# A four-layer graph network on one core: the loop over two graphs written out, and a new order of all steps

**Trace summary.** The page is one execution under the profiler, slowest core; times in us unless marked ns, Lnnn a source line. Parts: engine busy times, 40 slices in busy tenths (PEclk is TensorE's granted clock), DMA queues, the critical chain, the costliest instruction groups (busy, mean ns, idle before and its releaser), DMA issues.

```text
span 1429.5 us, 19563 instructions
## 1 busy us (share of the span) xinstructions
PE 1269.3 (89%) x5760; PEld 695.6 (49%) x5776; DVE 1020.0 (71%) x2377; ACT 775.0 (54%) x1489; POOL 333.9 (23%) x341
## 2 busy tenths in 40 slices
PE   2447899998999999899989989998999989998976
PEld 2333454645555553545545454555555454544443
DVE  1246687878878776877778787787878787876651
ACT  2315466575747554574756556574756656572432
POOL 4103031313214041312304131321404131310101
PEclk8666899999999999999999999999999999998889
DMA  4140505051230506032150606023050504121100
GB/s 114 39 72 2 140 2 140 8 102 47 58 84 32 118 9 141 8 73 68 43 105 8 139 8 139 9 56 84 31 118 8 139 8 105 37 61 44 38 8 7
DMA packets 65560, 87.72 MB, mean 61 GB/s; under 512 B 6608, under 2 KB 28624, under 8 KB 65488
## 3 DMA queue, kind: packets, MB, share of 16 engines
q1 hardware_dynamic: 65488, 86.94, 25.6%
HBM read 65.42 MB, written 20.97 MB: 60 GB/s over the span
## 4 chain that ended last, share of the span: by engine, by line
PE 69%; DVE 15%; issue 6%; ACT 3%; POOL 3%; DMA 2%; SPq 1%; DVEq 0%; POOLq 0%; ACTq 0%
PE p_out L1062 9%; PE p_exp L1050 8%; PE p_max L1041 7%; PE p_conv L1188 6%; PE p_conv L1220 5%; PE p_f L1138 5%; DVE maxes L639 5%; PE p_out L1220 4%; PE p_conv L1189 4%; PE p_conv L1190 4%; PE p_out L1213 4%; PE p_f L1130 2%; DMA k_st<-k_dram 2%; PE p_exp L1033 2%; DVE f_stat L622 1%
## 5 line engine op out<-in xcount | busy, mean ns | idle before, releaser
L639 DVE TENSOR_REDUCE maxes<-p_max 128x1 f32<-128x512 f32 x512 | 328.9, 685 | 152.8 <-PE p_max L1041 149.3
L878 ACT ACTIVATE pr<-p_exp 128x512 f32<-128x512 f32 x512 | 278.0, 595 | 161.9 <-PE p_exp L1050 148.1
L657 DVE SCALAR_TENSOR_TENSOR pr<-adj_T,pr 128x1024 f32<-128x1024 f32 x256 | 306.6, 1229 | 34.7 <-ACT pr L878 34.0
L1041 PE MATMUL p_max<-k_st,q_st 48*128 48x512 f32 x512 | 171.9, 509 | 62.6 <-DVE maxes L639 38.3
L1062 PE MATMUL p_out<-pr,vals 128*32 128x512 f32 x1024 | 177.6, 607 | 1.1 <-DVE pr L657 1.1
L1050 PE MATMUL p_exp<-q_st,k_st 50*128 50x512 f32 x512 | 148.8, 508 | 5.5 <-ACT pr L878 5.5
L1041 PEld LDWEIGHTS p_max<-k_st,q_st 48*128 48x128 f32 x512 | 71.2, 192 | 156.2 <-DVE maxes L639 97.1
L546 POOL TENSOR_SCALAR f_var<-f_mom 128x4 f32<-128x4 f32 x64 | 37.7, 589 | 466.3 <-DVE f_mom L626 466.3
L1188 PE MATMUL p_conv<-conv_h,w_conv2h 128*128 128x512 f32 x272 | 141.1, 519 | 1.8 <-DVE conv_l L786 0.5
L546 POOL TENSOR_SCALAR t_var<-t_mom 128x4 f32<-128x4 f32 x16 | 7.2, 452 | 529.8 <-DVE t_mom L626 529.8
L1050 PEld LDWEIGHTS p_exp<-q_st,k_st 50*128 50x128 f32 x512 | 60.9, 187 | 134.6 <-ACT pr L878 68.3
(11 more groups left out here) (171 smaller groups left out, 1911.2 us busy)
## 6 DMA issues: line engine op xcount, KB each, us to landing
adj_T<-adj_t SPq DMA_DIRECT2D x16, 1024.0 KB, 5.4
mask_T<-adj_t SPq DMA_DIRECT2D x16, 1024.0 KB, 7.7
q_st<-q_dram SPq DMA_DIRECT2D x96, 128.0 KB, 4.2
k_st<-k_dram SPq DMA_DIRECT2D x96, 128.0 KB, 6.8
q_dram<-q_part SPq DMA_DIRECT2D x32, 256.0 KB, 2.1
k_dram<-k_part SPq DMA_DIRECT2D x32, 256.0 KB, 2.2
x_in<-x SPq DMA_DIRECT2D x16, 256.0 KB, 7.2
out<-x SPq DMA_DIRECT2D x16, 256.0 KB, 2.3
```

The costliest lines, as they stand in the source:

```text
L639: dve.tensor_reduce(maxes[:, pair // 2, e, pair % 2, qb:qb + 1], p_max[:, e, :], AX.X, ALU.max).then_inc(s_mx, 1)
L657: dve.scalar_tensor_tensor(out=pr[:, r, :, :], in0=adj_T[:, att.par, t, :].unsqueeze(1).to_broadcast([P, 2, N]), scalar=ADJ_EPS, in1=pr[:, ...
L878: act.activation(pr[:, k % RING, b, :], p_exp[:, b, :], ACT.Exp).then_inc(s_e, 1)
L1041: pe.matmul(p_max[:, e, :], q_st[rows_, att.par, pair, qb * P:qb * P + P], k_st[rows_, att.par, pair, :], start=True, stop=True).then_inc( ...
```

**Timings so far.**

| what | value |
|---|---|
| median of 3 runs | 1431.29 us |
| the profiled execution: time, span | 1431.31 us, 1429.5 us |
| TensorE busy | 1269.3 us (89%) |
| VectorE busy | 1020.0 us (71%) |
| ScalarE busy | 775.0 us (54%) |
| GpSimd busy | 333.9 us (23%) |
| chain of waits, by engine | PE 69%, DVE 15%, issue 6% |
| mean granted TensorE clock | 0.936 |

**Reference program.**

```python
h = jnp.maximum(_layernorm(x), 0.0)
x = x + prelu(adj @ (h @ W) + bias)                        # layer 0, adj is [16, 512, 512]
h = jnp.maximum(_layernorm(x), 0.0)
xn = layernorm(h) * gamma + beta
L = eye - s_out[:, :, None] * adj * s_in[:, None, :]       # s_* = rsqrt of column and row sums
x = x + softplus(xn @ W_self + (L @ xn) @ W_neigh)         # layer 1
h = jnp.maximum(_layernorm(x), 0.0)
scores = q @ k.T / sqrt(16) + log(adj + 1e-6)              # layer 2, 8 heads of 16
x = x + (softmax(scores) @ v) @ Wo.T + bo
h = jnp.maximum(_layernorm(x), 0.0)
c = relu(bn1(conv1(h)))
x_conv = relu(bn2(conv17(c)) + h)                          # layer 3
A = exp(-dist(s, s)) * adj                                 # s = h @ w_se.T + b_se
x_nmp = A @ relu(h @ w_msg.T + b_msg)
x = x + gru(concat([x_conv, x_nmp]), h)
```

**Change tried.** All 20 iterations are written out, so every semaphore value is a constant. Every step has a new slot, and several steps of the tail's last part now stand in other places within the following iteration (a slot of 100 or more is the slot less 100 of the next iteration). The steps themselves, their operands, buffers and semaphores are the same.

```diff
--- before.py
+++ after.py
@@ -41,46 +41,36 @@
 NPAR = 17
 
 SLOTS = 100
+DEPTH = 5
 MAXES = 16
 EXPS = 16
 RING = 6
 SLOT = dict(
-
-    stats0=75, rstd0=77, shift0=84, relu0=94,
-
-    turn0=0, hT0=12, seq=14, seqcopy=15, gcn=25, neg=25, x1=27, degpow=48, degrs=48, stats1=29, rstd1=31,
-    shift1=32, relu1=34, stats2=36, rstd2=38, scale2=43, turn2=44, xnT=46, uv=48, vcopy=49, uscale=51,
-    softin=60, soft=65, x2=67, x2b=79, stats3=69, rstd3=71, shift3=72, relu3=74, turn3=75, hT3=76, qk=79,
-    qkcopy=81, qsplit=82, ksplit=87, v=90, vcopy3=95,
-
-    turnM0=37, splitM0=41, turnM1=64, splitM1=66, outcopy0=86, outcopy1=99,
-
-    outT=2, norm=4, turnY=8, yT=8, proj=13, x3=14, stats4=16, rstd4=18, shift4=19, relu4=22, turn4=23, hT4=24,
-    conv1=27, conv1relu=28, convsplit=31, emb=32, msg=46, parts=39, turnE=40, copyE=42, nmpT=68, xconv=88,
-    xrelu=89, grur=106, gater=99, gruz=95, gatez=98, gruh=109, gateh=110, grun=112, nin=113, nact=114,
-    new=119, back=120, x4=122,
+    stats0=75, rstd0=61, shift0=96, relu0=93, turn0=0, hT0=6, seq=6, seqcopy=34, gcn=22, neg=36, x1=22,
+    degpow=20, degrs=58, stats1=22, rstd1=4, shift1=32, relu1=47, stats2=47, rstd2=14, scale2=15, turn2=43,
+    xnT=48, uv=46, vcopy=52, uscale=51, softin=68, soft=63, x2=71, x2b=73, stats3=71, rstd3=57, shift3=73,
+    relu3=73, turn3=74, hT3=75, qk=78, qkcopy=81, qsplit=85, ksplit=87, v=89, vcopy3=97, turnM0=38, splitM0=53,
+    turnM1=63, splitM1=72, outcopy0=85, outcopy1=98, outT=0, norm=15, turnY=2, yT=30, proj=5, x3=17, stats4=18,
+    rstd4=0, shift4=19, relu4=35, turn4=19, hT4=36, conv1=27, conv1relu=36, convsplit=28, emb=38, msg=49,
+    parts=48, turnE=38, copyE=47, nmpT=67, xconv=92, xrelu=88, grur=101, gater=130, gruz=94, gatez=127,
+    gruh=103, gateh=131, grun=104, nin=117, nact=132, new=118, back=116, x4=119,
 )
 
 STEPS = dict(
-
-    max=(1, 3, 7, 10, 15, 21, 24, 31, 41, 44, 45, 49, 52, 56, 58, 61),
-    take=(2, 5, 8, 11, 21, 23, 30, 34, 43, 45, 47, 50, 53, 56, 59, 62),
-
-    scores=(51, 55, 57, 59, 64, 69, 71, 73, 77, 82, 83, 85, 87, 89, 91, 96),
-    exp=(52, 55, 58, 60, 68, 70, 72, 75, 78, 82, 84, 86, 88, 91, 92, 97),
-    probs=(54, 64, 71, 73, 77, 78, 80, 84, 86, 87, 90, 91, 93, 94, 96, 98),
-    use=(70, 73, 74, 81, 82, 82, 84, 85, 88, 88, 97, 97, 98, 98, 99, 99),
-
-    agg=(17, 18, 19, 23),
-    lap=(52, 54, 56, 58),
-    colsum=(11, 12, 16, 17),
-
-    conv2=(33, 34, 34, 35, 36, 37, 41, 50, 60, 61, 68, 72, 72, 76, 80, 86, 86),
-
-    dist=(42, 46),
-    near=(44, 48),
-    mask=(45, 49, 51, 53),
-    nmp=(63, 65, 66, 67),
+    max=(0, 1, 2, 4, 7, 17, 20, 36, 39, 43, 45, 47, 51, 52, 54, 58),
+    take=(0, 15, 17, 17, 19, 20, 23, 44, 54, 57, 58, 59, 61, 62, 66, 71),
+    scores=(47, 53, 54, 56, 58, 64, 69, 72, 75, 79, 81, 83, 90, 92, 95, 98),
+    exp=(53, 59, 60, 61, 66, 68, 72, 74, 81, 82, 83, 84, 87, 96, 96, 98),
+    probs=(65, 70, 71, 73, 74, 75, 78, 91, 93, 94, 96, 96, 97, 98, 98, 98),
+    use=(68, 68, 71, 71, 79, 80, 81, 81, 90, 91, 98, 98, 98, 98, 98, 98),
+    agg=(7, 7, 10, 17),
+    lap=(51, 51, 53, 54),
+    colsum=(31, 33, 34, 35),
+    conv2=(36, 36, 36, 36, 36, 37, 38, 40, 44, 50, 57, 58, 61, 72, 74, 78, 78),
+    dist=(42, 45),
+    near=(47, 49),
+    mask=(35, 45, 51, 52),
+    nmp=(58, 59, 59, 60),
 )
 
 
@@ -92,39 +82,31 @@
 class Graph:
 
 
-    def __init__(self, c, turn=None):
-        self.c, self.turn = c, turn
+    def __init__(self, c):
+        self.c = c
         self.par = c % 2
 
     def __add__(self, k):
-        return Graph(self.c + k, self.turn)
+        return Graph(self.c + k)
 
     def __sub__(self, k):
-        return Graph(self.c - k, self.turn)
+        return Graph(self.c - k)
 
     def index(self):
-        return self.c if self.turn is None else self.turn * 2 + self.c
+        return self.c
 
     def count(self, per, k=0):
 
-        first = per * self.c + k
-        if self.turn is None:
-            return max(first, 0)
-        assert first > 0
-        return self.turn * (2 * per) + first
+        return max(per * self.c + k, 0)
 
     def loads(self, k=1):
 
-        half = self.c // 2 + k
-        if self.turn is None:
-            return max(16 * half, 0)
-        assert half > 0
-        return self.turn * 16 + 16 * half
+        return max(16 * (self.c // 2 + k), 0)
 
 
 def is_first(graph):
 
-    return graph is not None and graph.turn is None and graph.c == 0
+    return graph is not None and graph.c == 0
 
 
 def wait(eng, sem, value):
@@ -145,17 +127,8 @@
 
 def pipeline(eng, iteration):
 
-    def graphs(newest):
-        return [newest - k for k in range(5)]
-
-    peeled = 6
-    for i in range(peeled):
-        iteration(*[Graph(i - k) if i >= k else None for k in range(5)])
-    with eng.Fori(0, (B - peeled) // 2) as turn:
-        iteration(*graphs(Graph(peeled, turn)))
-        iteration(*graphs(Graph(peeled + 1, turn)))
-    for i in range(B, B + 4):
-        iteration(*[Graph(i - k) if i - k < B else None for k in range(5)])
+    for i in range(B + DEPTH - 1):
+        iteration(*[Graph(i - k) if 0 <= i - k < B else None for k in range(DEPTH)])
 
 
 def placed(tail, late, slot):
```

**Outcome.** The kernel now needs 3.3% less time.

The kernel after takes 1386.26 us, the median of 4 runs (1374.9 to 1389.69), against 1431.66 us of 4 runs of the kernel before. The ratio is 0.9673 with a 95% interval of 0.9614 to 0.9733: 3.3% faster, 45 us. The four runs of after lie 15 us apart, those of before 4 us, though 13 later runs of before spread over 14 us (1425.9 to 1440.1). The profiled execution of after is its slowest run, 1389.69 us.

A forecast was written before the change was run, and what follows sets the result against it. TensorE was taken to bound the steady stretch, busy 459.31 of 486.00 us. From 1431 us, 11 for the loop and 15 for the order were subtracted, giving 1405 us, range 1380 to 1429.

The forecast's parts named there:

- 11 us for the loop: Ten looped graphs take 812.1 us; written out at 80.1 us each they take 801, 11 us less.
- 15 us for the order: New step order over the run: 1 us per graph from TensorE's gaps and overlapping maximum matmul pairs, 15 us in all.
- the stall of 5.98 us at the jump back: At the loop's first jump, 5.98 us of "issue" without releaser before the next reduction; the six matmuls after take 5.22 us.
- 1 us per graph of the gaps and the overlap together: TensorE: about 4.5 us idle per graph, and full overlap of half-height maximum matmul pairs up to 2.5; 1 us counted.
- The keys: Fewer probability products ahead of the k split, so stacked keys should arrive before the next graph's first maximum; no separate size.
- The rival: Sequence copy behind two column sums and last gate, plus six products: TensorE waits 1.5 us more per graph, 1444 us; slower 0.11.
- The six products in a row: Rival's second part: six products in a row at a turn's end; with the sequence copy, 1.5 us more TensorE wait per graph.
- Straight code brings no stall of its own: Writing the loop out adds no stall, as the 80.1 us per graph were read from straight code.

**Why the prediction was right, and where not.**

Predicted were 1405 us, with 1380 to 1429 as the range, from two sources: 11 us for the loop and 15 us for the order. Measured were 1386.3 us. Direction and range held; both terms were too small, and the one for the order stood on the wrong cause. That the range held is in part luck: the largest gain was not in the sum.

**The main cause.** The 45 us come from the loop written out and, the largest part, from the uses of the probabilities (the matmuls of the probabilities with the values, `p_out<-pr,vals`) placed side by side: eight groups per graph became six. The old order wholly written out took 1415.5 us, 16 us less than the 1431.6 us with its loop. The new order written out, but with the uses in the eight groups of the old order, took 1405.8 us: 10 us for all other moves together. The new order as it is took 1386.3 us: 19.5 us for the pairing. A lone use lasts 1.05 us and two together 1.06 us, two groups less per graph are 2 us x 16 = 32 us, and TensorE's busy time in the uses fell by 36 us (177.6 to 141.6). What the pairing gives and the time does not show went, for the most part, into a collision: a small VectorE product (deg_rs) took 3.12 instead of 0.16 us beside GpSimd's mask multiplications in five of 16 graphs of the traced run. With the masks held back until that product is done, the kernel took 1372.9 us, 13 us less. 19.5 + 13.3 = 32.8 us is close to the 32, but it is a sum over different kernels: the one with eight groups was not run with its masks held back, and its trace has one such long graph, of 82.0 us among graphs of 78.7 to 79.1, so some 3 us of the 32.8 may not belong to the pairing.

The 1405.8 us without the pairing are the 1405 us predicted, but by two errors that cancel: the loop gave 16 us and not 11, the other moves 10 us and not 15.

**The loop.** The prediction read 81.2 us per looped graph against 80.1 us for one in straight code and so 11 us in ten graphs. The comparison was the right one and the size off: in straight code throughout, a graph takes 79.5 us, and the time fell by 16 us (by 20 us with the new order, 1406.5 to 1386.3). One period of straight code, the last before the loop, was too small a sample; the two before it took 79.5 and 79.8 us. The prediction named the stall of 5.98 us at the jump back, and the slow matmuls behind it, as the cost. The four periods with a jump do hold 12.7 of the 17 us that the ten looped ones lie above 79.5 each. But with one jump left of four, and eight graphs still looped, the kernel took 1432.8 us, no less than before, so what the loop costs besides its jumps stays open.

**The order.** This is the step that failed. The prediction counted "1 us per graph of the gaps and the overlap together", the overlap being that of the maxima's pairs. Those fell from 171.9 to 161.5 us, 0.65 us per graph, and the exponentials' scores rose from 148.8 to 153.8 us, so the two together gave 0.3 us per graph. Gaps gave nothing: 4.2 us of TensorE's time per graph were idle before, 4.6 after. The uses, where the runs found 19.5 us at least, were not in the sum at all, although the timeline of before has the rows that price them (1.05 us for four matmuls, 1.06 us for eight) and the diff has the two lists that say how often each occurs.

**The keys.** The prediction expected the stacked keys sooner by the new order. In before TensorE waited for them four times in the steady part, 4.0 us together. In the trace of the old order written out no such wait is left, and the transfers land 6.3 us after their issue in the median, in after 7.5 us. So these waits went with the loop, and the order has no gain from it.

**The rival.** It had the sequence copy cost TensorE 1.5 us more per graph. The idle time before those matmuls went from 4.7 to 7.0 us over the whole run, 0.14 us per graph. The six products in a row that it named stand in a row in the old order too (24 matmuls, 3.55 us before, 3.35 after). "Straight code brings no stall of its own" held: twelve periods of the old order written out take 79.3 to 79.9 us.

**What to carry to other kernels.**

Matmuls with weights 32 columns wide that write to different blocks of rows cost as much alone as in pairs here, so count the pairs and the lone ones, not the matmuls; but bring a partner forward rather than hold one back where a ring of buffers waits for it (held back, it cost 61.5 us here). If a loop's waits hang on registers, the looped stretch can be compared with the code written out before it, over several periods. Where periods of one trace differ, compare the durations of small VectorE operations between long and short ones: here that found 13 us.

**What the runs showed of the hardware.**

- A VectorE product of two SBUF tiles of 128x8, 157 ns by itself, took 0.63 or 3.12 us while GpSimd ran four multiplications of 128x512, and ended with the second or the fourth. In the old order, where it starts together with one of them, it took 1.23 us in 14 of 16 graphs, about one multiplication (1.27 us). Reductions of VectorE that read PSUM went on beside the same GpSimd block at their 0.68 us. The Trainium skill ("GPSIMD Engine Reference", Specifications) names a contention on the SBUF interfaces with VectorE instructions that have two SBUF inputs; the 3.12 us and the 157 ns agree.
- At the loop's four jumps back VectorE stood still for 5.98, 4.37, 5.25 and 4.11 us, as the chain of waits of before shows, here at the third (start us, us, what; L154 is the loop):

```profile
884.61 0.06 DVEq L154
884.67 5.25 issue
889.92 0.06 DVEq L154
```

  The Trainium skill ("Runtime: NRT & Kernel Launch", Instruction fetch mechanics) has a jump outside the fetched window wait for a fetch of its target; this row agrees in that nothing else released the engine, while no run here shows the fetch itself.
- Behind two of the four jumps the granted clock fell. A window of before behind the third jump (stretch, length, busy us and count of TensorE, its weight loads, VectorE, ScalarE and GpSimd, then the granted clock, DMA share, GB/s):

```profile
892.00:896.00 4.00, 4.00 (x6) 1.51 (x6) 1.58 (x4) 0.00 (x0) 0.00 (x0) 0.60 0.40 152
```

  A clock of 0.60 is a stretch partly at 1.2 and partly at 2.4 GHz. Six gate matmuls of the chain took 4.45 us there and 5.22 us behind the first jump, but 2.77 us behind the second and the fourth, where the granted clock stayed at 1.00, the same as in a graph without a jump. The chain behind the second and the third jump:

```profile
723.06 4.37 issue
729.38 2.77 PE p_out L1220 x6
891.87 4.45 PE p_out L1220 x6
```

  Before these matmuls TensorE had been idle for 2.39 us at the first jump (two waits, 1.73 and 0.66) and 1.68 us at the third, against 0.78 and 0.62 us at the second and the fourth. The periods with a fallen clock are the long ones, 85.4 and 83.6 us against 81.0 and 80.7.
